# Image order, partition-wide transfers and the order of the late convolutions in a two-block convolution kernel

### Which function is being tuned?

```python
# first block
p = jnp.mean(x, axis=(2, 3))
h = relu(_bn(p @ rw1.T, rbn1_g, rbn1_b))
g = sigmoid(_bn(h @ rw2.T, rbn2_g, rbn2_b))
rweights = softmax(g @ rw3.T + rb3, axis=1)
w = jnp.einsum('be,eoihw->boihw', rweights, experts)
out = conv3x3(x, w)                      # one kernel per image
cw = sigmoid(_bn(relu(_bn(mean_hw(out) @ ca_w1.T)) @ ca_w2.T))
out = out * cw[:, :, None, None]
sp = concat([mean_c(out), max_c(out)])
out = out * sigmoid(_bn(conv7x7(sp, sa_w))) + x
# second block, on y = out
q1 = _pact(_bn(conv3x3(y, _wquant(w1)), g1, b1, m1, v1), a1)
q2 = _pact(_bn(conv3x3(q1, _wquant(w2)), g2, b2, m2, v2), a2)
return _pact(_requant(q2, s3) + _requant(y, s3), a3)
```

### Which lines change?

The images of a unit are numbered so that each group of x is four neighbouring images, and the load of a group has all 128 partitions as its outermost dimension. The loads of xb are split in two and have 32 channels outermost. Each result is written by four transfers of 32 channels, two on SyncE's queue and two on GpSimd's. The stages run in the order first convolution of units 0 and 1, second and third of unit 0, second and third of unit 1; the second convolution of unit 1 writes to the banks turn_ps, gate_ps and misc_ps. On ScalarE and VectorE the work follows that order, and some of it is moved behind the emptying of the first stage. On TensorE the small products of the gates and the routing sit after other taps, and there are more filler products (keep_warm).

```diff
@@ -61,9 +61,9 @@
 def build(nc, x, experts, w_rows, w_turned, params, band_rows, out):
     G = x.shape[0] // Q
 
-    x_a = x.rearrange("(u r s) c h w -> u s r c (h w)", u=UNITS, s=2)
-    x_b = x.rearrange("(u r s) c (h k) w -> u h (s c) r (k w)", u=UNITS, s=2, h=2)
-    out_b = out.rearrange("(u r s) c (h k) w -> u r h (s c) (k w)", u=UNITS, s=2, h=2)
+    x_a = x.rearrange("(g r) c h w -> g (r c) (h w)", r=Q)
+    x_b = x.rearrange("(u s r) c (h k) w -> u h s c r (k w)", u=UNITS, s=2, h=2)
+    out_b = out.rearrange("(u s r) c (h k) w -> u r h s c (k w)", u=UNITS, s=2, h=2)
 
     with ExitStack() as ctx:
...
-        STAGES = [(0, 0), (0, 1), (1, 0), (1, 1), (2, 0), (2, 1)]
+        STAGES = [(0, 0), (0, 1), (1, 0), (2, 0), (1, 1), (2, 1)]
+
+
+        EMPTIED_FIRST = {(0, 1): (0, 0), (1, 0): (0, 1), (2, 0): (1, 0), (2, 1): (2, 0)}
 
         def stage(kind, u):
-            return 2 * kind + u
+            return STAGES.index((kind, u))
...
+        def bank(kind, u, i):
+
+            if (kind, u) == (1, 1):
+                return (turn_ps[:, 0:HALF], turn_ps[:, HALF:2 * HALF], gate_ps[:, :], misc_ps[:, :])[i]
+            return conv_ps[i][:, :]
...
@@ -230,7 +239,7 @@
         @block.sync
         def _(sp):
             def load_group(g):
-                sp.dma_start(xa[:, g, :], x_a[g // 2, g % 2]).then_inc(x_in[g], 16)
+                sp.dma_start(xa[:, g, :], x_a[g]).then_inc(x_in[g], 16)
 
             load_group(0)
             load_group(1)
...
                 for h in range(2):
-                    sp.dma_start(xb[2 * C * h:2 * C * (h + 1), u, :, :], x_b[u, h]).then_inc(xb_in[u], 16)
+                    for s in range(2):
+                        sp.dma_start(xb[quad(2 * h + s), u, :, :], x_b[u, h, s]).then_inc(xb_in[u], 16)
 
             for u in range(UNITS):
                 for r in range(Q):
                     sp.wait_ge(res_ok, Q * u + r + 1)
-                    sp.dma_start(out_b[u, r], conv[:, u, r, :]).then_inc(out_done, 16)
-            sp.wait_ge(out_done, 16 * UNITS * Q)
+                    for s in range(2):
+                        sp.dma_start(out_b[u, r, 0, s], conv[quad(s), u, r, :]).then_inc(out_done, 16)
+            sp.wait_ge(out_done, 16 * UNITS * Q * 2)
+            sp.wait_ge(low_done, 16 * UNITS * Q * 2)
 
         @block.gpsimd
...
+            for u in range(UNITS):
+                for r in range(Q):
+                    pool.wait_ge(res_ok, Q * u + r + 1)
+                    for s in range(2):
+                        pool.dma_start(out_b[u, r, 1, s], conv[quad(2 + s), u, r, :]).then_inc(low_done, 16)
...
-                nc.scalar.activation(dst, conv_ps[i][:, :], ACT.Relu, scale=bn_scale[:, kind - 1:kind],
+                nc.scalar.activation(dst, bank(kind, u, i), ACT.Relu, scale=bn_scale[:, kind - 1:kind],
...
             for g in (2, 3):
                 for half in range(2):
                     sum_x(g, half)
-            route_mixed(0)
+            mixed_centre(0)
+            mixed_right(0)
             route_hidden(1)
             route_gate(1)
             route_softmax(1)
-            route_mixed(1)
+            mixed_centre(1)
             for r in (0, 2):
                 empty_first(0, r)
+            mixed_right(1)
             chan_hidden(0)
             chan_gate(0)
             chan_scale(0)
@@ -420,19 +441,18 @@
             halo(0)
             spatial_gate(1)
             gate_turned(1)
+            act.wait_ge(bn_ok, 1)
+            quantise(1, 0, 0)
+            quantise(1, 0, 2)
             halo(1)
-            act.wait_ge(bn_ok, 1)
-            for u in range(UNITS):
-                for i in (0, 2):
-                    quantise(1, u, i)
             quantise(2, 0, 0)
             quantise(2, 0, 2)
-            finish(0, 0)
-            finish(0, 1)
+            for r in range(Q):
+                finish(0, r)
+            quantise(1, 1, 0)
+            quantise(1, 1, 2)
             quantise(2, 1, 0)
             quantise(2, 1, 2)
-            finish(0, 2)
-            finish(0, 3)
             for r in range(Q):
                 finish(1, r)
 
...
             def second_inputs(u):
                 quantise(1, u, 1)
-                second_input(u, 0)
                 quantise(1, u, 3)
-                for i in range(1, Q):
+                for i in range(Q):
                     second_input(u, i)
 
...
-            route_mixed(0)
+            mixed_left(0)
+            mixed_right(0)
...
-            route_mixed(1)
+            mixed_left(1)
             empty_first(0, 1)
             empty_first(0, 3)
+            mixed_right(1)
...
-            gates(1)
             dve.wait_ge(bn_ok, 1)
             second_inputs(0)
+            gates(1)
+            results(0)
             second_inputs(1)
-            results(0)
             results(1)
...
-                if n == 0 and stage(kind, u):
-                    last, v = STAGES[stage(kind, u) - 1]
+                if n == 0 and (kind, u) in EMPTIED_FIRST:
                     for i in range(Q):
-                        pe.wait_ge(*emptied(last, v, i))
+                        pe.wait_ge(*emptied(*EMPTIED_FIRST[kind, u], i))
...
             keep_warm(6, early)
             for n in range(TAPS):
                 tap_products(0, 0, n)
-                if n == 0:
+                if n == 1:
                     route_hidden(1)
-                if n == 2:
+                if n == 3:
                     route_gate(1)
-                if n == 3:
+                if n == 4:
                     route_logits(1)
-                if n == 5:
+                if n == 6:
                     route_spread(1)
-                if n == 6:
+                if n == 7:
                     route_mix(1)
             turn_scales()
+            keep_warm(4, misc_ps[:, :])
             for n in range(TAPS):
                 if n == 0:
                     chan_hidden(0)
                 tap_products(0, 1, n)
-                if n == 0:
+                if n == 1:
                     chan_gate(0)
-                if n in (2, 3, 5, 7):
-                    turn_pixels(0, (2, 3, 5, 7).index(n))
+                if n == 4:
+                    turn_pixels(0, 0)
+                    turn_pixels(0, 1)
+                if n == 6:
+                    turn_pixels(0, 2)
+                if n == 8:
+                    turn_pixels(0, 3)
             pe.wait_ge(w2_int_ok, 1)
-            keep_warm(6, gate_ps[:, :])
+            keep_warm(5, gate_ps[:, :])
             spatial_conv(0)
             chan_hidden(1)
+            keep_warm(2, early)
             chan_gate(1)
+            keep_warm(4, early)
+            turn_gates(0)
             keep_warm(3, early)
-            turn_gates(0)
-            keep_warm(2, early)
             spread_gates(0, (0, 1, 2, 3))
-            for r in range(Q):
-                turn_pixels(1, r)
+            turn_pixels(1, 0)
+            turn_pixels(1, 1)
+            keep_warm(14, gate_ps[:, :])
             for n in range(TAPS):
                 tap_products(1, 0, n)
-                if n == 1:
+                if n == 2:
+                    turn_pixels(1, 2)
+                    turn_pixels(1, 3)
+                if n == 6:
                     spatial_conv(1)
-                if n == 3:
+                if n == 8:
                     turn_gates(1)
-                if n == 4:
-                    spread_gates(1, (0, 1))
-                if n == 6:
+            spread_gates(1, (0, 1))
+            keep_warm(5, gate_ps[:, :])
+            for n in range(TAPS):
+                tap_products(2, 0, n)
+                if n == 2:
                     spread_gates(1, (2, 3))
             for n in range(TAPS):
                 tap_products(1, 1, n)
-            for u in range(UNITS):
-                for n in range(TAPS):
-                    tap_products(2, u, n)
+            pe.wait_ge(*emptied(2, 0, 0))
+            keep_warm(8, early)
+            for n in range(TAPS):
+                tap_products(2, 1, n)
```

More of the change, by code:

```diff
@@ L161, in build @@
         halo_ok = sem("halo_ok")
-        out_done = sem("out_done")
+        out_done, low_done = sem("out_done"), sem("low_done")
         idle_ok, border_ok, zero_wgt, prep_ok = sem("idle_ok"), sem("border_ok"), sem("zero_wgt"), sem("prep_ok")
@@ L299, in _ @@
             for u in range(UNITS):
-                pool.wait_ge(xb_in[u], 16 * 2)
+                pool.wait_ge(xb_in[u], 16 * 4)
                 for r in range(Q):
@@ L332, in route_softmax, with mixed_centre @@
                                      bias=r_max[:, u:u + 1], accum_out=r_den[:, u:u + 1]).then_inc(rnum_ok, 1)
-            def route_mixed(u):
+            def mixed_centre(u):
                 act.wait_ge(mix_mm, u + 1)
@@ L338, in route_mixed, with mixed_right @@
                     nc.scalar.activation(dst, src, ACT.Copy).then_inc(mixed_act, 1)
+            def mixed_right(u):
                 for r in range(Q):
@@ L499, in route_matrix, with mixed_left @@
```

(12 more changed lines are left out.)

### What does the profiler show before the change?

One profiled execution on the slowest core, in us unless ns is written; L12 is line 12 of the kernel. 1 busy time (PEld: TensorE's weight loads), 2 busy tenths in 40 slices (PEclk: granted clock), 3 DMA queues, 4 the chain that ended last, 5 costly groups with the idle time before them and its releaser, 6 DMA issues.

```text
span 166.5 us, 4350 instructions
## 1 busy us (share of the span) xinstructions
PE 92.9 (56%) x1984; PEld 49.2 (30%) x1984; DVE 56.0 (34%) x146; ACT 36.4 (22%) x85; POOL 18.0 (11%) x36
## 2 busy tenths in 40 slices
PE   7910993885959998853999619949473000000000
PEld 2400360222623445422456305727252000000000
DVE  1022331420694636269513760051586600000000
ACT  3011135410276004532001050030336600000000
POOL 2023100000103200048002350000000000000000
PEclk9996599699996999695699987995999555555555
DMA  3622224997100000000000000000001111111111
GB/s 78 174 105 103 106 106 150 219 184 161 60 0 6 0 4 0 4 0 0 4 0 4 4 0 0 4 4 4 4 14 47 51 51 51 51 51 51 51 51 42
DMA packets 3777, 8.32 MB, mean 50 GB/s; under 512 B 176, under 2 KB 944, under 8 KB 3760
## 3 DMA queue, kind: packets, MB, share of 16 engines
q1 hardware_dynamic: 3472, 7.86, 16.4%
q10 hardware_dynamic: 288, 0.20, 0.5%
HBM read 5.96 MB, written 2.10 MB: 48 GB/s over the span
## 4 chain that ended last, share of the span: by engine, by line
PE 42%; DMA 14%; DVE 12%; issue 5%; ACT 4%; SPq 1%; ACTq 0%; DVEq 0%
DMA xa<-in_x 14%; PE conv_ps L724 13%; PE conv_ps L736 12%; PE conv_ps L748 6%; DVE levels L593 3%; PE turn_ps L809 3%; DVE conv L577 2%; DVE y L582 2%; PE misc_ps L822 2%; PE turn_ps L705 1%; SPq L233 1%; PE conv_ps L844 1%; PE conv_ps L850 1%; PE turn_ps L844 1%; DVE ratio L610 1%
## 5 line engine op out<-in xcount | busy, mean ns | idle before, releaser
L724 PE MATMUL conv_ps<-xa,mixed 32*32 32x496 f32 (+3 forms) x576 | 24.0, 669 | 5.8 <-ACT mixed L338 3.4
L736 PE MATMUL conv_ps<-y,w_int 32*32 32x496 f32 (+3 forms) x576 | 23.3, 641 | 4.9 <-DVE levels L593 4.9
L850 PE MATMUL conv_ps<-idle 128*128 128x512 f16 x48 | 16.5, 496 | 1.2 <-DVE idle L449 1.2
L736 PEld LDWEIGHTS conv_ps<-y,w_int 32*32 32x32 f32 x576 | 12.3, 109 | 12.3 <-issue 10.0
L748 PE MATMUL conv_ps<-qa,w_mat 32*32 32x496 f16 (+3 forms) x576 | 10.6, 429 | 5.5 <-DVE levels L593 4.2
L593 DVE TENSOR_SCALAR levels<-conv_ps,bn_scale,bn_bias 128x512 uint8<-128x512 f32 x8 | 6.4, 806 | 17.6 <-PE conv_ps L736 10.1
L563 DVE TENSOR_REDUCE stats<-turn_ps 128x16 f32<-128x512 f32 x16 | 10.1, 685 | 5.6 <-PE turn_ps L809 5.5
L724 PEld LDWEIGHTS conv_ps<-xa,mixed 32*32 32x32 f32 x576 | 7.3, 110 | 12.6 <-issue 7.7
L748 PEld LDWEIGHTS conv_ps<-qa,w_mat 32*32 32x32 f16 x576 | 8.3, 90 | 8.4 <-issue 4.3
L385 ACT ACTIVATE levels<-conv_ps,bn_bias,bn_scale 128x512 uint8<-128x512 f32 x8 | 5.8, 772 | 21.8 <-PE conv_ps L736 12.0
L809 PE MATMUL turn_ps<-params_sb,conv 128*128 128x128 f32 x32 | 5.9, 320 | 5.0 <-DVE stats L563 4.9
(11 more groups left out here) (113 smaller groups left out, 88.8 us busy)
## 6 DMA issues: line engine op xcount, KB each, us to landing
xa<-in_x SPq DMA_DIRECT2D x4, 512.0 KB
xb<-in_x SPq DMA_DIRECT2D x4, 512.0 KB, 13.3
out<-conv SPq DMA_DIRECT2D x8, 256.0 KB
ex<-in_experts SPq DMA_DIRECT2D x1, 576.0 KB, 14.8
band<-in_band_rows SPq DMA_DIRECT2D x1, 384.0 KB, 15.2
w_raw<-in_w_rows SPq DMA_DIRECT2D x2, 144.0 KB
w_cols<-in_w_turned SPq DMA_DIRECT2D x2, 144.0 KB
params_sb<-in_params ACTq DMA_DIRECT2D x1, 128.5 KB, 2.2
```

What stands on the lines that cost most here:

```text
L724: return nc.tensor.matmul(dst, mixed[quad(row), u, a, b, s::2], src[:, rows + top:rows + low, left + b - 1:right + b - 1], start=start, st ...
L736: return nc.tensor.matmul(dst, w_int[quad(row), 0, C * (3 * a + b):C * (3 * a + b + 1)], src[:, a + top:a + low, left + b - 1:right + b - ...
L850: nc.tensor.matmul(ps, idle[:, 0:P], idle[:, :], start=True, stop=True)
```

### How long did it take before?

| | before |
|---|---|
| time, median of 3 runs | 169.67 us (169.38 to 172.48) |
| the profiled execution: its time / its span | 168.36 us / 166.5 us |
| PE busy | 92.9 us (56%) |
| DVE / ACT / POOL busy | 56.0 / 36.4 / 18.0 us |
| DMA moved | 8.32 MB, mean 50 GB/s |

### What was expected?

It took the end to be set by narrow output transfers at 51 GB/s and the start by slow group loads. From 169.67 us it took 29 (output), 10 (start), 3 (middle) and 1 (first stage): about 126.5 us, range 120 to 133.

### What happened to the run time?

Change in run time: -29.3%.

The changed kernel takes 120.02 us (median of 4 runs, 119.11 to 121.20) beside 169.52 us for the kernel before on the same chip: 49.5 us less, a ratio of 0.7069 with a 95% interval of 0.6984 to 0.7154. Its profiled execution took 120.70 us, with a span of 118.9 us.

A forecast was written before the change was run, and what follows sets the result against it.

The forecast's parts named there:

- start term: Start to first convolution: wide loads at 201 GB/s let it start near 19.5 us instead of 29.74, 10 us less.
- late stages: Second and third convolutions: same products in another order, with fillers; results of unit 0 hidden, its levels not; counted zero.
- The output: After the last result: 32 transfers with 32 channels outermost, some 200 GB/s, tail about 5 us instead of 33.9, 29 less.
- The first stages: First convolutions: 1 us gained from the emptying of the first stage.
- The middle: Second convolution of unit 0, waiting for unit 1's turned pixels: two of those now come later, giving back 3 us.
- The fillers: Filler products in the late stages, within the term for reordered products that was counted at zero.

### Why the forecast had the main cause right and was 6.5 us too high

**The main cause is the shape of the transfers.** Before, TensorE waited for x, and at the end the kernel wrote for 34 us with no engine at work, because the transfers had an outermost dimension of four or two and moved at 103 to 106 and at 51 GB/s. With every transfer of the change and none of its new order the old kernel takes 127.74 us: 41.7 of the 49.5 us are the transfers', and 7.7 us come with the rest of the change, the order.

The forecast was 126.5 us, within 120 to 133. Measured were 120.02 us in the median of all four runs, at the very bottom of that range, and 119.33 in the median of three, below it. Two steps of its sum failed. The first is the size of the start term: it put the wide loads of x at 201 GB/s, they came at up to 419, and the term was 12.9 us and not 10. The second is the late stages, which it put at nothing and which gave 2.3 us.

**The output** was forecast to leave 5 us of tail instead of 33.9, 29 us less. It left 4.5 us, 29.4 less. Before, each result was one transfer with an outermost dimension of 2, and it moved at 51 GB/s with 0.13 of the sixteen engines busy, which is two of them. With nothing changed but a split that puts 64 rows outermost, on one queue, the kernel took 142.87 us, its tail was 5.4 us and the rate 165 GB/s. With transfers of the same size, number and queue but an outermost dimension of 2 the rate was 51 GB/s again, beside wide loads, at 157.48 us. Part of the agreement of 4.5 with 5 us is luck: the output of unit 1 was to overlap mostly with the computation of its results, at 200 GB/s; but the tail moved 157 GB/s, so that some 0.7 MB of its 1.05 MB, an estimate from 4.5 us at 157 GB/s, still left after the last result.

The Trainium skill, "DMA: Bandwidth & Descriptors", section "Why a DMA increments its semaphore by 16 and not by 1", says that a transfer is spread over the largest number of engines, at most 16, that divides the outermost dimension on both its sides; the shares of this case agree with it for the narrow shapes, 0.13 at an outermost 2 and 0.26 at 4, where two and four of sixteen are 0.125 and 0.25, and with 64 outermost the share was 0.71.

**The start** was forecast to win 10 us and won 12.9. The reason was right, a size was off: I took 201 GB/s for the wide loads, and x came at 396 to 419. The 201 were read where the sixteen engines were all busy (share 1.08), but with packets of 1 to 3 KB of the second copy of x and of weights; a packet of an x group is 4 KB. The changed kernel has both: stretches (bounds, length, busy us of PE, PEld, DVE, ACT, POOL, then PEclk, DMA share, GB/s) of x in 4 KB packets and of the second copy in 2 KB packets, and above them one of x in the kernel before.

```profile
21.00:27.00 6.00, 5.31 (x39) 3.19 (x37) 1.38 (x8) 1.49 (x7) 0.00 (x0) 1.00 0.26 103
...
4.00:6.00 2.00, 2.00 (x6) 0.76 (x5) 1.23 (x8) 0.72 (x2) 0.40 (x2) 1.00 1.07 418
...
18.00:22.45 4.45, 4.45 (x120) 1.69 (x113) 0.58 (x3) 0.70 (x2) 0.00 (x0) 1.00 1.07 203
```

So a full share didn't mean the same rate. With only the loads and the image numbers changed the first convolution started at 16.0 us, and the kernel took 157.48 us. In the changed kernel the second pair of sums began at 6.27 us and not at my 8.5, and the last group was there by 12.7 us, so that ScalarE's sums over it no longer held up its copies; I had that group land at 16.5 us and set the start of the convolutions by it. The chain from the second sums to the end of the mix was 9.2 us, beside the forecast 9.4.

**The first stages** were forecast to win 1 us and lost 1.2. The gain was to come from an earlier emptying of the first stage. It starts 0.6 us after the last tap, where it was 0.7: the copies moved behind it take 1.2 us, but the mixing of unit 1 now runs one tap later, and the copies that stay ahead of the emptying end later by 1.1 us of that. The loss is that TensorE stands still for 3.6 us in the middle of the first stage, where it was 2.4 us before; with the old loads that gap was once 5.0 us too, so the difference isn't shown to come with the change.

**The middle** was forecast to win 3 us by turning two of unit 1's images later, and won 4.2: the second convolution of unit 0 starts 0.1 us after its last input is written, where it was 3.6 us, and that input is written 0.7 us sooner after unit 1's first convolution has begun.

**The late stages** were forecast at zero: the same products in another order. This is the step that failed in kind. I set unit 0's results, now hidden behind a convolution, against its levels, now no longer made beneath one, and left the gates of unit 1 out of the account. Before, TensorE stood still for 4.9 us ahead of unit 1's second convolution and twice for 2.1 us ahead of the third ones, each time until the banks of the stage just ahead were emptied; in the changed kernel none of these waits is left; one of 1.1 us for VectorE's casts is new, and fillers and gaps with no named wait take up more of the gain. With the new order of the earlier work and the old late order the kernel takes 126.11 us (the median of four runs is 128.23): the second convolution of unit 1 then waits 6.1 us for the border rows of its own input, which the gates finish late, and for the banks that ScalarE empties after them. Putting the third convolution of unit 0 between the two covers that wait. The stretch from unit 0's second convolution to the last result is 50.3 us, beside 52.5 us before, 53.0 us with only the transfers changed, and 56.7 us with the old late order, in an execution 2.2 us longer than its 126.11. So the two moves are a pair: with the old late order, 2.1 of the 3.1 us by which unit 0's second convolution starts sooner than with the transfers alone are lost again before unit 1's starts. I had counted the first move as won by itself. That run places the gate products in one way only, and another place may lose less.

**The fillers** were counted at nothing, and no worth of theirs can be told from the spread of the runs: without 35 of them the kernel takes 120.21 us, a ratio of 0.7146 to the old kernel beside 0.7069, with intervals that overlap. The clock does differ with them: 96 products took 3.34 us behind fillers, at a granted clock of 1.00, and 4.75 us behind 3.5 us of idleness, at 0.64. That their own time and the waits around make up for it would fit; no run shows it.

The terms that were off add up to the miss: 2.9 us at the start, 2.3 late, 1.2 in the middle and 0.4 of the tail, less 2.2 in the first stages, is 4.6 us, the 47.6 us by which the span fell less the 43 forecast. The remaining 1.9 us are that the medians fell by 49.5 us and not by 47.6: the profiled execution before was 1.2 us under its median, the one after 0.7 above.

### What carries over to other kernels?

For every transfer, look at the outermost dimension of both sides and at the DMA share in its stretch: here 0.13 with no engine at work was a transfer on two of sixteen, and a split that puts the partitions or channels outermost costs one line. Give the rate of a well shaped load its own row before using a mixed stretch for it. When a piece of work is moved out of one stage, ask which stage then waits for what it ends in: the move and the order behind it have to be judged together.

### What did the runs show of the hardware that I had not expected?

GpSimd's queue treats a narrow shape otherwise than SyncE's. With an outermost dimension of 2 on both, the share rose to 0.61 and 129 GB/s while both were active, and fell to 0.13 and 47 GB/s when only SyncE's half was left. The half on GpSimd's queue went in 256 packets of 4 KB with 1920 of 4 or 8 bytes beside them, and in the changed kernel, with 32 outermost, in 256 of 4 KB with 256 of 4 bytes. The Trainium skill, "DMA: Bandwidth & Descriptors", section "Why a DMA increments its semaphore by 16 and not by 1", says that transfers of this kind from SyncE always take the lowest engines, while GpSimd's take neighbouring ones that move on from transfer to transfer; the share agrees, but no run here shows which engines were used.

TensorE stood still once in the first stage of every kernel, with no wait that the profile names. The stretch of the changed kernel with the one behind it, and the page's line of the queue that the gap is traced to below (packets, MB, share of 16 engines):

```profile
22.45:26.03 3.58, 0.01 (x1) 0.00 (x0) 0.00 (x0) 0.00 (x0) 0.00 (x0) 1.00 0.61 133
26.03:30.00 3.97, 3.96 (x75) 1.31 (x83) 0.59 (x3) 0.36 (x2) 0.00 (x0) 0.64 0.18 43
...
q8 instruction: 15, 0.25, 0.9%
```

It lasted 2.4 us before, 3.6 in the changed kernel, 5.0 in the run with the wide output alone and 4.1 to 4.7 in the others, each time with the DMA engines full at its beginning; the like gaps in the third convolutions, with the DMA engines nearly idle, are 1.2 to 1.8 us.

The trace has more on it. Each of these gaps goes with one of the 15 packets of 16 KB on the queue q8, whose kind is instruction, and TensorE goes on 1.3 to 1.6 us after that packet has ended (not every such packet has a gap): in the changed kernel the packet ran from 23.34 to 24.69 us and TensorE from 26.03 on, before from 36.15 to 37.74 and from 39.20, and with the wide output alone from 37.20 to 38.63 and from 40.08. In the first stage the packet started between 0.7 us before the gap and 2.2 us after its beginning, and took 1.35 to 1.6 us; in a gap of 1.3 us in the changed kernel's third convolution, with few other transfers, it had started 1.0 us ahead of the gap and took 0.96. These times fit a TensorE that waits for its instructions, and a packet that comes late because the loads stand ahead of it; neither is shown, as no run moved the loads away from the packet.
